# Products of the identity after each state update in a recurrence's last periods

**Profile.** How to read it: one execution, slowest core, us unless ns; L and a number is a source line. 1 busy time by engine, 2 the same in 40 slices (tenths; PEclk the granted TensorE clock), 3 DMA queues, 4 the chain that set the end, 5 groups by cost and what they waited for, 6 DMA issues and landing times. The chain is left out here.

```text
span 1472.6 us, 58309 instructions; the slowest of 8 cores (1457.8 to 1472.6 us)
## 1 busy us (share of the span) xinstructions
PE 1176.2 (80%) x24870; PEld 873.6 (59%) x24870; DVE 1142.7 (78%) x2979; ACT 867.5 (59%) x1817; POOL 712.4 (48%) x686
## 2 busy tenths in 40 slices
PE   4246888888888889987875798998778888898885
PEld 2135666666676677766642466666556666665663
DVE  5888988999899998854234888897878888898761
ACT  5345555555566666563233477777667776776662
POOL 1436666666667676765111444443434444453420
PEclk9566787777889888998757899999999999999995
DMA  4000000000000000000032011131131131121010
GB/s 120 1 1 3 3 4 4 4 3 4 4 4 4 4 4 5 4 4 4 3 104 81 12 31 30 31 106 30 29 106 30 31 106 31 58 79 30 16 43 9
DMA packets 23379, 43.43 MB, mean 29 GB/s; under 512 B 4849, under 2 KB 15537, under 8 KB 22354
## 3 DMA queue, kind: packets, MB, share of 16 engines
q1 hardware_dynamic: 23122, 39.71, 9.1%
HBM read 22.27 MB, written 0.26 MB: 15 GB/s over the span
## 5 line engine op out<-in xcount | busy, mean ns | idle before, releaser
L2095 PE MATMUL ps<-layer_wqkv,xs 128*128 128x512 f32 x392 | 189.9, 615 | 20.1 <-DVE k_parts L2380 5.9
L1494 DVE TENSOR_TENSOR_SCAN ps<-small_consts,ps 128x64 f32<-128x64 f32 x512 | 150.1, 293 | 22.8 <-DVE rc_resets L1448 0.9
L634 POOL TENSOR_TENSOR rc_state_decayed<-rc_state,rc_p 128x256 f32<-128x256 f32 x128 | 91.9, 718 | 94.1 <-DVE rc_state L1509 92.8
L2079 POOL TENSOR_TENSOR pr<-pr,rs 128x1024 f32<-128x1024 f32 x32 | 60.9, 1902 | 133.0 <-DVE rs L2442 133.0
L2095 PEld LDWEIGHTS ps<-layer_wqkv,xs 128*128 128x128 f32 x392 | 71.6, 197 | 84.7 <-issue 83.8
L1481 DVE TENSOR_TENSOR ps<-rc_thresholds,ps 128x60 f32<-128x60 f32 x512 | 113.1, 221 | 10.5
L2291 ACT ACTIVATE pt<-ps 64x512 f32<-64x512 f32 x128 | 75.5, 590 | 60.9 <-PE ps L2160 58.6
L2052 POOL COPY xs<-xa 64x160 f32<-64x160 f32 x33 | 15.8, 478 | 175.8 <-PE ps L2095 107.1
L2073 POOL TENSOR_TENSOR kr<-kr,k_parts 128x1024 f32<-128x1024 f32 x33 | 77.7, 2355 | 41.7 <-DVE k_parts L2380 41.2
L2147 PE MATMUL ps<-kt,qt 64*32 64x64 f32 x4096 | 67.2, 222 | 32.1 <-ACT kt L2269 27.0
L2244 ACT ACTIVATE squares<-ps 128x1024 f32<-128x1024 f32 x65 | 66.6, 1024 | 43.9 <-PE ps L2095 43.0
(11 more groups left out here) (319 smaller groups left out, 3455.9 us busy)
## 6 DMA issues: line engine op xcount, KB each, us to landing
vs<-vs SPq DMA_DIRECT2D x33, 384.0 KB, 3.5
layer_wqkv<-in_wqkv SPq DMA_DIRECT2D x6, 1536.0 KB, 8.7
vs<-vs SPq DMA_DIRECT2D x32, 128.0 KB, 3.4
layer_wo_pairs<-in_wo SPq DMA_DIRECT2D x6, 512.0 KB, 8.8
layer_w<-in_w SPq DMA_DIRECT2D x6, 341.0 KB, 7.0
layer_w<-in_w SPq DMA_DIRECT2D x6, 192.0 KB, 6.2
x_stream<-in_x SPq DMA_DIRECT2D x4, 256.0 KB, 8.0
gate_wff<-in_L_attn_Wff SPq DMA_DIRECT2D x3, 256.0 KB, 3.2
```

Source lines behind the costliest of these rows:

```text
L634: return pool.tensor_tensor(out, x, y, ALU.mult)
L1494: dve.tensor_tensor_scan(links[:, to:to + SCAN], s.ratios, links[:, link(k):link(k) + SCAN], 0.0, ALU.mult, ALU.add).then_inc(q["resets"], 1)
L2095: ins = pe.matmul(ps[:, bank0 + m, :], xs[:, j % 2, HALO:HALO + TILE], wqkv[:, l % 2, col + 512 * m:col + 512 * m + 512], start=True, stop ...
```

**Starting point.**

- device time, median of 3: 1554.54 us (1491.75 to 1554.56)
- the profiled execution's own time: 1474.43 us
- its span (slowest core; the cores lie between 1457.8 and 1472.6): 1472.6 us
- TensorE busy: 1176.2 us, 80%
- VectorE busy: 1142.7 us, 78%
- ScalarE busy: 867.5 us, 59%
- GpSimd busy: 712.4 us, 48%
- mean granted TensorE clock of the 8 cores: 0.865 to 0.881

**Computes.**

```python
h = silu(causal_conv(rms(x, norm_in_w)))             # x: (2, 2048, 128), 8 heads of 64
q, k, v = heads(h @ Wq), heads(h @ Wk), heads(h @ Wv)  # q, k are normed
drive = heads(h @ Wspike)
def step(carry, ins):                                # over the 2048 tokens
    s, mem = carry
    mem = 0.9 * mem + dt
    spike = (mem > 0.5)
    mem = mem - spike * 0.5
    alpha = sigmoid(at + asp * spike)                # 1 where no spike is active
    beta = sigmoid(bt + sum(spike * bsp)) * active
    s = s * alpha[..., None]                         # s: (2, 8, 64, 64)
    pred = einsum('bhk,bhkv->bhv', kt, s)
    s = s + (beta * kt)[..., None] * (vt - pred)[:, :, None, :]
    out = einsum('bhk,bhkv->bhv', qt, s)
    return (s, mem), out
y = x + rms_by_head(out) @ Wo * gate
y = y + silu(z @ Wff1) * (z @ Wff3) @ Wff2           # z = rms(y)
# then six layers of windowed attention (window 32, 16 heads of 64) and a gated feed-forward
```

**Patch.** In periods 15 to 18 each place of a state update on TensorE (u = 2, 6, 10, 14, 18, 22, 26 in the loop) is followed by two products of the 128 x 128 identity with 256 columns of `conv_out`. They write the bank `CHAIN`, which nothing reads any more by then. The calls stand in the loop whether or not the period has a state update, so they are also made in periods 17 and 18: 28 calls, 56 products.

```diff
                 pe.wait_ge(q["cleared"], 2)
+                def stream(p):
+
+                    if p >= NG - 1:
+                        pe.wait_ge(q["al_in"], NG)
+                        for _ in range(2):
+                            pe.matmul(ps[:, CHAIN, 0:256], s.ident, s.conv[:, 0:256], start=True, stop=True)
+
                 for p in range(FIRST_PERIOD, LAST_PERIOD):
...
                     run(matrices, p, 2)
                     run(state, p - 1, 2)
+                    stream(p)
                     run(matrices, p, 3)
...
                     run(state, p - 1, 6)
+                    stream(p)
                     run(elements, p + 1, 11)
...
                     run(state, p - 1, 10)
+                    stream(p)
                     run(matrices, p, 7)
...
                     run(state, p - 1, 14)
+                    stream(p)
                     run(matrices, p, 11)
...
                     run(state, p - 1, 18)
+                    stream(p)
                     run(output, p - 2, 21)
...
                     run(state, p - 1, 22)
+                    stream(p)
                     run(fronts, p + 2, 29)
...
                     run(state, p - 1, 26)
+                    stream(p)
                     run(matrices, p, 20)
```

**Forecast.** It took TensorE and a chain through VectorE to bind together in the recurrence's last periods. Terms 4.5 + 1.5 + 0 + 7.5 - 4 = +9.5 us; from a 1554.54 us median it predicted 1563 us, between 1490 and 1580.

**Effect.** New time over old: 1.0092, so slower.

| | before | with the pairs |
|---|---|---|
| device time, median of 24 runs | 1493.20 us (1474.75 to 1555.97) | 1505.84 us (1489.98 to 1570.17) |
| ratio, 95% interval | | 1.0092 [1.0052, 1.0131] |
| mean span of the 8 cores, averaged over 14 runs | 1469.7 +- 0.8 us | 1484.2 +- 0.8 us |
| the profiled execution's own time | 1474.43 us | 1505.77 us |

The change makes the kernel 0.9% slower. The third line averages the spans of all eight cores (+- is the standard error; the kernel before is taken from the 14 runs beside the first three experiments); it says +14.5 us, with a standard error of 1.1, and scatters less than the slowest core. In the profiled execution of the changed kernel cores 0 to 3 ran the six layers at a lower granted clock (0.91 to 0.92 against 0.95 to 0.96), which also happens to the kernel before in some executions, so its layers are read on cores 4 to 7.

A forecast was written before the change was run, and what follows sets the result against it.

The forecast's parts named there:

- its own sum: Whole kernel: 4.5 + 1.5 + 0 + 7.5 - 4 = +9.5 us, mostly the tail.
- The dense run in front of the block's end: After the last output product: nine pairs run 7.8 us, of which about 7.5 us delay the next stage.
- Period 15, charged with 4.5 us: Recurrence, full clock: seven pairs take 6.1 us on an engine idle a sixth of the time; 4.5 us charged.
- Period 16, charged with 1.5 us: State steps at half clock: gain about 4.5 us if pairs keep full clock, else lose about 8; 1.5 us loss taken.
- strongest way to the other side: Full clock holds from period 15, steps and output shorten, next stages keep it; faster by over 2%: 0.03.
- Period 17, charged with 0: Among the output's products: what the pairs cost, a full clock there gives back, 0.
- The gate stage, credited with 4 us: Stage after the recurrence: starts at full clock; its first products and those after them save about 4 us.

The follow-up runs named there:

- the first three experiments: Changed kernel without its nine last pairs, ratio 1.0102; kernel before with those nine pairs alone, 1.0168; changed kernel with four gate-stage products instead of them, 1.0031.
- run 256: Not a follow-up run: "run" is a verb here, the layers' small products execute 256 instructions, one block of code, in a few microseconds.

**Why the prediction was right in its direction and wrong in its size and in three of its steps.**

The prediction was 1563 us, 8.5 us above a median before of 1554.54 us (its own sum is +9.5 us), mostly from a dense run of products in front of the block's end.

**The main cause.** Of 14.5 us that the mean span of the cores grew, two parts are of like size. The first is TensorE's nine pairs behind the last output product: from that product to the first one of the gate stage the kernel took 2.63 us before and 10.05 us after, 7.4 us more on each core, and 2.63 us again in both kernels without these nine pairs. The second, almost 6 us, is not in the work at all: the 56 products are 224 TensorE instructions, these move the borders of the code's blocks of 256 in the six layers behind, and TensorE then stands without code at other and more places (8.3 us per core at the borders against 5.7). It was shown from both sides. With only 72 tiny instructions added in a wait of 3.4 us the kernel before took 18.8 us more; with 32 tiny instructions added to the changed kernel, so that the sum is 256, its excess fell from 14.5 to 8.8 us, and the layers from 676.5 (cores of like clock) to 671.1 us. These 8.8 us are what the stretches up to the first layer sum to (8.7 us in the changed kernel). One size stays open: in the one profiled execution the layers of the changed kernel are only 2.7 us longer than before on cores of like clock, so the almost 6 us rest on the spans of many runs.

The delay in front of the gate stage is not given back later, as far as the runs can tell. Three comparisons are of kernels whose block borders lie at one place. With both filled up to a whole block, the changed kernel is 5.7 us longer up to the first layer than the one without its nine last pairs, and 3.4 +- 1.7 us in mean span. The kernel with the nine pairs alone is 6.2 us longer up to there than the one with 72 tiny instructions, and 6.4 +- 1.8 us in mean span. And with 64 narrower products in place of the nine pairs the kernel is 29.9 us longer up to there than the one before, and 31.2 +- 1.1 us in mean span.

**The base.** The predicted time stood on a median of three, 1554.54 us; over 24 runs the kernel before has 1493.20 us. With +8.5 us from there it would have been 1502 us, against 1505.84 measured. The absolute number missed by 57 us through its base, and the range down to 1490 us held the time only since it allowed for that. That the growth came out of the right order is luck in part: 3.1 us too much for period 15 stands against 3.8 us too little for the gate stage and almost 6 us that were not thought of. The predicted growth was 0.55%, the measured one 0.92% [0.52, 1.31].

**The dense run in front of the block's end: right.** 7.5 us predicted, 7.4 us measured.

**Period 15, charged with 4.5 us: wrong size.** It grew by 1.4 us (34.1 to 35.5). The prediction took it to run at full clock, from one stretch of core 0, and let most of the seven pairs' 6.1 us come onto the path. But the granted clock of the period was 0.76 to 0.85 on the eight cores before and 0.88 to 0.96 with the pairs, so TensorE's busy time grew only from 28.7 to 32.3 us. Its idle time shrank from 5.5 to 3.2 us. Of the 5.5 us, 5.0 are "issue", that is waits for nothing that the profile shows; on core 0 of the kernel before, from 685 to 719 us:

```profile
PE ps L794 <- issue: 4.9, 3, 2.2
PE ps L952 <- issue: 1.4, 1, 1.4
```

**Period 16, charged with 1.5 us: about the sum, wrong picture.** It took 1.3 us more (20.5 to 21.8) in the two profiled executions, but without pairs it took anything from 19.6 to 23.1 us in four kernels, so a growth is not shown. The prediction doubted that the clock would hold; it did, with a mean of 0.91 to 1.00 on the eight cores. But it had read half clock from core 0, the slowest one. Before the change seven steps took 24.5 us on cores 0 and 4 and 17.5 us on cores 1 and 5. With the pairs all took 21.3 to 23.1 us: the slow ones gained about 3 us, the fast ones lost about 4, as a pair does not fit into the 0.61 us in which TensorE waits for the new state. The prediction's strongest way to the other side, a clock that holds and shortens the steps, came true in its first half alone: the clock held, and the three periods together took 69.3 us instead of 67.8.

**Period 17, charged with 0: small miss.** The clock gave back 1.2 us more than the pairs cost (13.2 to 12.0 us).

**The gate stage, credited with 4 us: wrong.** It took 31.7 us before and 31.5 after. The prediction let the stage start, and stay, at full clock. The clock was at full when the nine pairs ended, but between them and the stage's first product lie 2.08 us in which TensorE waits at the barrier and for ScalarE, and on seven of the eight cores the clock was back at half 0.3 to 2.0 us after the stage's start, for 3.4 to 6.8 us. On the eighth it did not fall there, and the stage took 29.9 us. With four products put into just that idle time the clock held past the start of the stage on all cores, and the stage took 29.8 us; even then the gain was under 2 us, as the stage also waits for VectorE and ScalarE. So the credit failed twice: the clock was not kept, and what it is worth there was put at more than double. The Trainium skill, "TensorE: Matmul & The Clock Gate", section "What's actually happening", says that "the default state is throttled, and activity releases the throttle"; the trace agrees in so far as the clock held where TensorE was kept at work, and shows that 8 us of dense work bought nothing past an idle 2 us on seven of eight cores. One run does not agree: 27 us of products with 72 columns, with no idle time between them, left the clock at half.

**What the sum left out: everything behind the gate stage.** The layers' instructions are the same in both kernels, and the prediction put their change at nothing. It is not nothing, since their code is loaded while it runs: with the borders put back to where they were, the changed kernel's mean span was 5.5 +- 1.1 us shorter. Of the terms of the sum, this is the one that was furthest off.

**What to carry to other kernels.**

In a long straight-line program an edit on TensorE's side has a second effect: it moves the code's block borders for all that follows. Before a difference of one per cent is put down to an edit, add tiny products in a wait until the instructions added to TensorE, those for semaphores among them, make a whole block of 256, and compare again; and look for idle times of TensorE put down to "issue", above all where other DMA is under way. Products that only keep the clock up must lie in a wait, just ahead of the work that is to run fast, and never between the last real product and a barrier: there each microsecond of them delays the next stage.

**What the runs showed of the hardware that was not expected.**

- Where the small products of the layers run 256 instructions in a few microseconds, code arrives late: stops of 1 to 2 us are common, and of 3 to 7 us where the weights' DMA is under way (5.10 us with 88.7% of DMA time on the weights' queue). 72 instructions in a wait cost 1.2% of the kernel in this way.
- 27 us of products with 72 columns, TensorE and its weight loads both busy for 5.00 of 5.00 us, left the granted clock at 0.50. In the run with the nine pairs alone it rose from 0.50 to 1.00 before they ended, on all eight cores. Which difference between the two it is, no run shows.
